# First stages of a transformer layer: weight loads, constants and job order rearranged

## The edit

1. The small constants (biases, scales, a 4x4 identity) come in one load, the identity and the mask in another; before there were ten loads.
2. Wk and Wv are loaded as float32 on the queue that also loads x, in eight pieces of 1 MB, and ScalarE casts them to bfloat16. Before, GpSimd's queue cast them on the way in. Its first two loads of Wq now wait for the sixth cast.
3. In the first stage V jobs still stand before K jobs. In the others they go in turn, V, K, V, K, and the norms KN of a stage move from the first V job of the next stage to its first K job.
4. The 16 Q jobs of a part come inside the following stage: the first four in turn with its V jobs, then the other twelve, then its K jobs. In the last part they stand at the end as before.
5. The copy of a core's own tokens on GpSimd stands behind the last K job of a stage, no longer behind the last V job.

```diff
     for r in range(NCH):
-        big = [("V", r, t4) for t4 in range(4)] + [("K", r, g) for g in range(4)]
...
+        vs = [(("V", r, i), []) for i in range(4)]
+        ks = [(("K", r, i), []) for i in range(4)]
         if r == 0:
+            big = vs + ks
...
+        elif r % 4 == 0:
+            s = r // 4 - 1
+            qs = [(("Q", s, h), []) for h in range(16)]
+            big = [x for pair in zip(vs, qs) for x in pair] + qs[4:] + ks
+            for t, (_, inside) in zip(nxt, vs + ks):
+                inside.append((7, t))
+            vs[0][1].append((13, ("KN", r - 1, 0)))
+            qs[1][1].append((8, ("CK", s, 0)))
+            for g in range(3):
+                qs[4 * g + 4][1].append((12, ("QN", s, g)))
+                qs[4 * g + 5][1].append((8, ("CQ", s, g)))
+            ks[0][1].append((13, ("QN", s, 3)))
+            ks[1][1].append((13, ("CQ", s, 3)))
         else:
-            for i, t in enumerate(nxt):
-                inside[i].append((7, t))
-        if r and r % 4 == 0:
-            inside[0].append((13, ("QN", r // 4 - 1, 3)))
-            inside[1].append((13, ("CQ", r // 4 - 1, 3)))
-        elif r:
-            inside[0].append((13, ("KN", r - 1, 0)))
-        jobs += list(zip(big, inside))
-        if r % 4 == 3:
...
-            jobs += [(("Q", s, h), inside[h]) for h in range(16)]
+            big = [x for pair in zip(vs, ks) for x in pair]
+            for t, (_, inside) in zip(nxt, big):
+                inside.append((7, t))
+            ks[0][1].append((13, ("KN", r - 1, 0)))
+        jobs += big
...
         def sync_program(e):
             e.dma_start(out=xb[0][:], in_=x_in[0:128, :]).then_inc(s_x_ld[0], 16)
-            e.dma_start(out=ident_f[:], in_=ident_in[:, :]).then_inc(s_id, 16)
-            for j in range(1, 6):
+            e.dma_start(out=idm_f[:], in_=idm_in[:, :]).then_inc(s_id, 16)
+
+            def load_wkv(i):
+                src = wv if i < 4 else wk
+                e.dma_start(out=wst[i][:], in_=src[:, 2048 * (i % 4):2048 * (i % 4 + 1)]
+                            ).then_inc(s_wst[i % 6], 16)
...
+            for i in range(4):
+                load_wkv(i)
+            load_x(1)
+            load_wkv(4)
+            load_x(2)
+            e.dma_start(out=cst[:], in_=cst_in[:, :]).then_inc(s_const, 16)
+            load_wkv(5)
+            load_x(3)
             e.dma_start(out=ktab[:], in_=ktab_in[0]).then_inc(s_ktab, 16)
+            for i in range(6, 8):
+                e.wait_ge(s_wkv, i - 5)
+                load_wkv(i)
+            load_x(4)
+            load_x(5)
             for j in range(6, 8):
                 e.wait_ge(s_xn, j - 5)
...
         def gpsimd_program(e):
-            for i in range(4):
-                e.dma_start(out=wvb[:, 2048 * i:2048 * (i + 1)],
-                            in_=wv[:, 2048 * i:2048 * (i + 1)]).then_inc(s_wv_ld[i], 16)
-            for i in range(4):
-                e.dma_start(out=wkb[:, 2048 * i:2048 * (i + 1)],
-                            in_=wk[:, 2048 * i:2048 * (i + 1)]).then_inc(s_wk_ld[i], 16)
...
+            e.wait_ge(s_wkv, 6)
             e.dma_start(out=wqb[0][:], in_=wq[:, 0]).then_inc(s_wq_ld[0], 16)
             e.dma_start(out=wqb[1][:], in_=wq[:, 1]).then_inc(s_wq_ld[1], 16)
...
+            def cast_wkv(i):
+                e.wait_ge(s_wst[i % 6], 16 * (i // 6 + 1))
+                dest = wvb if i < 4 else wkb
+                e.activation(out=dest[:, 2048 * (i % 4):2048 * (i % 4 + 1)], in_=wst[i][:],
+                             func=AF.Identity).then_inc(s_wkv, 1)
+
             root(0)
+            cast_wkv(0)
...
+                        if a == 0:
+                            for i in range(1, 4):
+                                cast_wkv(i)
...
+                        if a == 0:
+                            cast_wkv(4 + b)
```

More of the change, by code:

```diff
@@ L43, in job_order @@
     for r in range(NCH):
-        big = [("V", r, t4) for t4 in range(4)] + [("K", r, g) for g in range(4)]
         nxt = [("T", 4 * (r + 1) + i // 2, i % 2) for i in range(8)] if r + 1 < NCH else []
-        inside = [[] for _ in range(8)]
+        vs = [(("V", r, i), []) for i in range(4)]
+        ks = [(("K", r, i), []) for i in range(4)]
         if r == 0:
+            big = vs + ks
             for i in range(3):
-                inside[i] = [(3, ("T", i + 1, 0)), (9, ("T", i + 1, 1))]
+                vs[i][1].extend([(3, ("T", i + 1, 0)), (9, ("T", i + 1, 1))])
@@ L50, in job_order @@
             for i in range(4):
-                inside[4 + i] = [(4, nxt[2 * i]), (10, nxt[2 * i + 1])]
-        else:
-            for i, t in enumerate(nxt):
-                inside[i].append((7, t))
-        if r and r % 4 == 0:
-            inside[0].append((13, ("QN", r // 4 - 1, 3)))
-            inside[1].append((13, ("CQ", r // 4 - 1, 3)))
-        elif r:
-            inside[0].append((13, ("KN", r - 1, 0)))
-        jobs += list(zip(big, inside))
-        if r % 4 == 3:
[L62 to L68, removed]
-            jobs += [(("Q", s, h), inside[h]) for h in range(16)]
+                ks[i][1].extend([(4, nxt[2 * i]), (10, nxt[2 * i + 1])])
+        elif r % 4 == 0:
[11 more added lines that the diff above has]
+            ks[1][1].append((13, ("CQ", s, 3)))
+        else:
+            big = [x for pair in zip(vs, ks) for x in pair]
+            for t, (_, inside) in zip(nxt, big):
+                inside.append((7, t))
+            ks[0][1].append((13, ("KN", r - 1, 0)))
@@ L70, in job_order @@
+        jobs += big
+    qs = [(("Q", 3, h), []) for h in range(16)]
+    qs[0][1].append((12, ("KN", 15, 0)))
+    qs[1][1].append((8, ("CK", 3, 0)))
+    for g in range(3):
+        qs[4 * g + 4][1].append((12, ("QN", 3, g)))
+        qs[4 * g + 5][1].append((8, ("CQ", 3, g)))
+    jobs += qs
     for o in range(16):
@@ L240, in build_program @@
     wo = nc.dram_tensor("wo_t", [128, 16, 2048], F32, kind="ExternalInput").ap()
[L241 to L244, removed]
+    cst_in = nc.dram_tensor("cst", [128, 148], F32, kind="ExternalInput").ap()
     wg_d = nc.dram_tensor("wg8", [128, 44, 2048], U8, kind="ExternalInput").ap()
@@ L247, in build_program @@
     wd_d = nc.dram_tensor("wd8", [128, 16, 44 * 128], U8, kind="ExternalInput").ap()
-    sg_t = nc.dram_tensor("sg_t", [128, 44], F32, kind="ExternalInput").ap()
-    su_t = nc.dram_tensor("su_t", [128, 44], F32, kind="ExternalInput").ap()
-    sd_t = nc.dram_tensor("sd_t", [128, 16], F32, kind="ExternalInput").ap()
     ktab_in = nc.dram_tensor("ktab", [16, 128, 1024], F32, kind="ExternalInput").ap()
     qtab_in = nc.dram_tensor("qtab", [4, 128, 1024], F32, kind="ExternalInput").ap()
-    mask_in = nc.dram_tensor("mask", [128, 128], F32, kind="ExternalInput").ap()
-    ident_in = nc.dram_tensor("ident", [128, 128], F32, kind="ExternalInput").ap()
+    idm_in = nc.dram_tensor("idm", [128, 256], F32, kind="ExternalInput").ap()
     out = nc.dram_tensor("out", [16, 128, OWN], F32, kind="ExternalOutput").ap()
@@ L302, in build_program @@
     QT = R3 + NSLOT * (4096 + 4128)
[L304 to L310, removed]
+    cst = take("cst_s", [128, 148], F32)
+    bqs, bks, bvs, bos = cst[:, 0:16], cst[:, 16:20], cst[:, 20:24], cst[:, 24:40]
+    sgs, sus, sds, id4 = cst[:, 40:84], cst[:, 84:128], cst[:, 128:144], cst[0:4, 144:148]
     ident_bf = take("ident_bf", [128, 128], BF16)
-    id4 = take("id4", [4, 4], F32)
     maskb = take("maskb", [128, 2, 64], BF16)
@@ L335, in build_program @@
     xe = [at(f"xe{i}", R3 + 8192 * i, [128, D], F32) for i in range(4)]
-    ident_f = at("ident_f", R3 + 32768, [128, 128], F32)
-    mask_f = at("mask_f", R3 + 33280, [128, 128], F32)
+    idm_f = at("idm_f", R3 + 32768, [128, 256], F32)
+    WST = [QT, QT + 8192, QT + 16384, R2, R2 + 8192, R2 + 16384, QT, QT + 8192]
+    wst = [at(f"wst{i}", WST[i], [128, 2048], F32) for i in range(8)]
     xbuf = [xb[0], xb[1]] + xe + [xb[j % 2] for j in range(6, 64)]
@@ L376, in build_program @@
         s_vones = sem("v_ones")
-        s_wk_ld = [sem(f"wk_ld{i}") for i in range(4)]
-        s_wv_ld = [sem(f"wv_ld{i}") for i in range(4)]
+        s_wst = [sem(f"wkv_ld{i}") for i in range(6)]
+        s_wkv = sem("wkv_cast")
         s_x_ld = [sem(f"x_ld{i}") for i in range(2)]
@@ L474, in sync_program @@
             e.dma_start(out=xb[0][:], in_=x_in[0:128, :]).then_inc(s_x_ld[0], 16)
-            e.dma_start(out=ident_f[:], in_=ident_in[:, :]).then_inc(s_id, 16)
-            for j in range(1, 6):
-                e.dma_start(out=xbuf[j][:], in_=x_in[128 * j:128 * (j + 1), :]).then_inc(
-                    s_x_ld[1] if j == 1 else s_xe_ld[j - 2], 16)
-            e.dma_start(out=mask_f[:], in_=mask_in[:, :]).then_inc(s_const, 16)
-            e.dma_start(out=bqs[:], in_=bq_t[:, :]).then_inc(s_const, 16)
@@ L481, in sync_program @@
-            e.dma_start(out=bks[:], in_=bk_t[:, :]).then_inc(s_const, 16)
-            e.dma_start(out=id4[:], in_=ident_in[0:4, 0:4]).then_inc(s_const, 16)
```

(57 more changed lines are left out.)

## What the kernel has to compute

```python
xn = _layernorm(x, axis=-1)
x = x + _L0_attn_ref(xn, Wq, bq, Wk, bk, Wv, bv, Wo, bo) \
      + _L0_ffn_ref(xn, wq_gate, s_gate, wq_up, s_up, wq_down, s_down)
# attention: q = xn @ Wq + bq ; k = xn @ Wk + bk ; v = xn @ Wv + bv ; rope(q, k)
#            softmax(causal(q @ k.T / sqrt(128))) @ v, then @ Wo + bo
# feed-forward: gate = silu(qlinear(xn)); up = qlinear(xn); qlinear(gate * up)
#            qlinear: W = (uint8 weight - 128) * scale per output row
```

## Where the time went without the edit

| | us |
|---|---|
| median of 3 runs | 4191.3 (4184.17 to 4193.08) |
| the profiled execution | 4195.62 |
| span of its slowest core | 4194.0 |
| TensorE matmuls busy in the span | 3882.0 (93%) |
| ScalarE busy | 1474.6 (35%) |
| VectorE busy | 1423.7 (34%) |
| GpSimd busy | 423.4 (10%) |

### Its profile

How to read it: one execution, slowest core, us unless ns; L and a number is a source line. 1 busy time by engine, 2 the same in 40 slices (tenths; PEclk the granted TensorE clock), 3 DMA queues, 4 the chain that set the end, 5 groups by cost and what they waited for, 6 DMA issues and landing times.

```text
span 4194.0 us, 66783 instructions; the slowest of 8 cores (4170.3 to 4194.0 us)
## 1 busy us (share of the span) xinstructions
PE 3882.0 (93%) x25236; PEld 2055.6 (49%) x25236; DVE 1423.7 (34%) x1999; ACT 1474.6 (35%) x1778; POOL 423.4 (10%) x974
## 2 busy tenths in 40 slices
PE   4768888999999999999997799999999999999998
PEld 2324444555566655666664344444444444444443
DVE  5755674555444333210111122222222222222221
ACT  1213335666677777888883000101000010010000
POOL 0002222222211111110110000000000000000000
PEclk8889899999999999999998899999999999999999
DMA  7463345334433144424425411111132211111222
GB/s 177 133 154 88 115 121 101 113 100 130 80 93 102 49 115 102 124 62 112 102 67 101 108 40 36 41 37 53 51 107 85 96 41 39 37 41 40 85 87 81
DMA packets 223648, 361.29 MB, mean 86 GB/s; under 512 B 97640, under 2 KB 134760, under 8 KB 215144
## 3 DMA queue, kind: packets, MB, share of 16 engines
q1 hardware_dynamic: 203240, 285.70, 23.3%
q0 software_dynamic: 20096, 71.31, 9.2%
HBM read 346.40 MB, written 65.08 MB: 98 GB/s over the span
## 4 chain that ended last, share of the span: by engine, by line
PE 81%; DVE 7%; DMA 6%; issue 3%; SPq 1%; ACT 1%; POOL 0%; DVEq 0%; ACTq 0%; POOLq 0%
PE P L1048 15%; PE P L1056 14%; PE P L1200 14%; PE P L1099 11%; PE P L1079 10%; PE P L1157 4%; PE P L1179 4%; PE P L1170 4%; PE P L1152 3%; DMA wqb<-wq_t 3%; DMA xt<-x_ownT 2%; DVE stats L718 1%; PE P L1146 1%; DVE t L776 1%; PE P L1160 1%
## 5 line engine op out<-in xcount | busy, mean ns | idle before, releaser
L986 ACT ACTIVATE ptb<-P,ccol 128x1024 bf16<-128x1024 f32 (+7 forms) x1280 | 1218.0, 964 | 570.5 <-PE P L1079 488.1
L1099 PE MATMUL P<-vring,ptb 128*128 128x129 bf16 x8704 | 711.1, 221 | 36.3 <-DVE attb L811 22.4
L1099 PEld LDWEIGHTS P<-vring,ptb 128*128 128x128 bf16 x8704 | 592.6, 98 | 279.4 <-issue 66.4
L1079 PE MATMUL P<-qt,kring 128*128 128x512 bf16 (+7 forms) x2560 | 671.5, 344 | 1.7 <-ACT ptb L986 1.0
L1028 ACT ACTIVATE fgo<-P,sgs 128x512 f32<-128x512 f32 x176 | 120.9, 687 | 1509.2 <-PE P L1048 1509.2
L1048 PE MATMUL P<-xnf,wgb 128*128 128x512 bf16 x2816 | 624.9, 380 | 8.9 <-DVE ost L912 8.4
L1056 PE MATMUL P<-xnf,wub 128*128 128x512 bf16 x2816 | 622.1, 379 | 0.0
L1200 PE MATMUL P<-gu,wdb 128*128 128x512 bf16 x2816 | 608.1, 379 | 0.0
L1048 PEld LDWEIGHTS P<-xnf,wgb 128*128 128x128 bf16 x2816 | 275.7, 98 | 343.9 <-issue 13.8
L1056 PEld LDWEIGHTS P<-xnf,wub 128*128 128x128 bf16 x2816 | 275.7, 98 | 332.1
L1200 PEld LDWEIGHTS P<-gu,wdb 128*128 128x128 bf16 x2816 | 275.6, 98 | 332.2
(11 more groups left out here) (78 smaller groups left out, 2031.0 us busy)
## 6 DMA issues: line engine op xcount, KB each, us to landing
xb<-x_perm SPq DMA_DIRECT2D x60, 1024.0 KB, 5.8
wqb<-wq_t POOLq DMA_DIRECT2D x64, 512.0 KB, 6.0
wg<-wg SPq DMA_DIRECT2D x88, 256.0 KB, 2.8
wu<-wu SPq DMA_DIRECT2D x88, 256.0 KB, 3.1
wd<-wd SPq DMA_DIRECT2D x32, 704.0 KB, 6.8
vring<-v_scr SPq DMA_DIRECT2D x40, 516.0 KB, 7.5
kring<-kt_scr SPq DMA_DIRECT2D x40, 512.0 KB, 5.2
wob<-wo_t POOLq DMA_DIRECT2D x32, 512.0 KB, 7.5
```

Of the source, the lines that this page charges most:

```text
L986: e.activation(out=ptb[i % 4][:, :, c0:512], in_=SB[i % 2][:, :, c0:512], func=AF.Exp, scale=EXPS, bias=ccol[:, h:h + 1]).then_inc(s_p, 1)
L1079: mm = e.matmul(out=SB[i % 2][:, t, c0:512], lhsT=kring[n % NSLOT][:, kt * 128:(kt + 1) * 128], rhs=qt[:, h * 512 + c0:(h + 1) * 512], sta ...
L1099: mm = e.matmul(out=AVQ[:, qi, 0:129], lhsT=ptb[i % 4][:, t, qi * 128:(qi + 1) * 128], rhs=vring[n % NSLOT][:, kt, :], start=(p == 0 and t ...
```

## A guess before measuring

The prediction took waits between the engines to bound the kernel up to about 300 us, then a nearly always busy TensorE. Its terms, 20 + 16 + 4 + 5 = 45 us saved, gave 4146 us, range 4122 to 4173.

## Timing with the edit

New time over old: 0.9931, so faster.

| | before | after |
|---|---|---|
| median of all executions, us | 4191.3 | 4163.1 |
| ratio to before | | 0.9931 (95% interval 0.9916 to 0.9946) |
| the profiled execution, us | 4195.62 | 4166.84 |
| span of its slowest core, us | 4194.0 | 4165.3 |
| first K job begins, us (core 3) | 67.47 | 67.10 |

The kernel is 28 us faster, 0.7%. It lies in the range that was forecast, but 17 us above the point.

The account below looks back on a forecast made before the run.

Parts of the forecast that it names:

- 20 us here: Stages one to three: K and V in turn and norms two jobs later save 6 to 7 us each, 20 us.
- the one on the first Q jobs: First Q jobs, waiting 30.3 us for weights: V jobs between the first four save 16 us, the clock 4 us.
- the 16 us: First four Q jobs: a V job between two fills the wait for Q weights, saving 16 us.
- The 4 us: Stretch of the first Q jobs: 4 us from the clock, granted at 0.76 there against 0.91 before it.
- The start, counted as zero: Start, up to the first K job: merged constants help, uncast weights go ahead of the V store; zero us.
- The feared case: Single queue delivers later, K starts some 20 us later, waits in stages only move: about 4205 us; slower given 0.05.
- Attention, 5 us forecast: Later Q stages and norms, under attention: they wait less, saving 5 us.

## Afterwards

### Why the sum came out at 28 us and not at 45

**The measured gain comes from the stages before attention.** A stage computes V and K of 512 tokens in four V jobs and four K jobs of 16 matmuls; then the norms sum the squares of K, which VectorE has to supply. With K and V jobs in turn and the norms one job later, the norms of the fourth stage began at 226.8 us where they had begun at 245.1 (mean of the 8 cores): 18.3 us earlier, and 20.3 in a second profile of the changed kernel. With the norms put back by one job they began at 238.0, so taking turns gives 7 us and the later norms 11. The prediction had 20 us here, from the wait for the squares (34.5 us in five waits before, 6.1 in three after). It was right in size and in mechanism, though it had the norms two jobs later and the diff sets them one job later. TensorE's idle time was not work that VectorE lacked the time for, since VectorE's busy time rose from 44.2 to 53.3 us of 60 in these stages; it was VectorE's work coming in a lump right ahead of the job that needed it.

**The step that failed is the one on the first Q jobs.** It said: a V job between two Q jobs fills the gap in which the next Q weights load, 16 us, and 4 us more by the clock. The first half of that came true: on core 3 the weight waits between the fourth norms and attention were 16.7 us before the change and none is left, and in the first 460 us they fell from 30.2 to 8.4. What the step left out is that a V job needs more than its operands. Its result must leave through one of two buffers, by a store on SyncE's queue, and this is just the moment at which SyncE issues the first five pairs of ring loads, which bring finished K and V into the buffers of attention. The store of the first V tile, evicted at 230.3 us, was issued at 259.9 and landed at 277.3; the third tile waited for that buffer, and the fourth V job stood 23.1 us. With the Q jobs ahead of the V jobs as before the change, and everything else changed, the kernel took 0.9926 of the time before (0.9889 to 0.9963), against 0.9931. Attention then ended 3.7 us later on the mean of the 8 cores (2196.9 against 2193.2 us), but 4.8 us earlier on the four cores of the second die. As it stands the mixing brings nothing that these runs can tell from zero, where 20 us were forecast.

**That the order of one queue makes this wait was shown by two runs.** With the four V stores on ScalarE's queue the fourth V job waited 1.1 us instead of 23.1, though the next V eviction then waited for an x tile behind the same ring loads, and attention began 12 us earlier. With four of the five pairs of ring loads issued behind the V stores neither wait was there, and attention began 22.5 us earlier on core 3 than in the changed kernel run beside it. Of these, 9.3 us had been lost again by the end of the first unit of attention, 7.4 of them as waits for Q weights (11.3 instead of 3.9 us). The slowest core gained 6 us.

These runs also show that the 16 us were lost rather than never there. Compared with the run without mixing, attention ended 14.8 us earlier with the V stores on ScalarE's queue (2182.1 against 2196.9 us, mean of 8 cores, run beside it; 6.0 us on the second die alone), and 16.6 us earlier with the later ring loads (2180.3 us, not run beside it). The size stays open within these figures.

The Trainium skill says in "DMA: Bandwidth & Descriptors", section "Issuing engines are not separate DMA queues", that starting transfers from several engines saves only the sequencer's issue time, since all run on the same 16 DMA engines. The trace agrees for the bulk: ring loads issued later on SyncE's queue came back as waits for the Q weights, which GpSimd issues. For a short store behind long loads the measurement says more: on SyncE's queue the V stores took up to 17.4 us from issue to landing besides some 30 us in line, on ScalarE's own queue 4.6 to 10.4 us.

**The clock.** The 4 us were to come from a denser stretch ahead of attention. It did not get denser: the granted clock from 240 to 300 us was 0.77, against 0.76 before. Where the ring loads stood behind the V stores and the 23 us wait was gone, the clock came: 0.92 from 225 to 273 us (start and end, length, busy time of TensorE, its weight loads, VectorE, ScalarE and GpSimd with their counts, granted clock, DMA share, GB/s):

```profile
225.00:273.00 48.00, 39.57 (x182) 16.63 (x180) 27.56 (x48) 4.33 (x9) 3.25 (x6) 0.92 0.84 194
```

These 48 us hold nearly the work that the changed kernel does in 71 us on the same core, at a clock of 0.77:

```profile
225.00:296.00 71.00, 43.84 (x185) 18.10 (x183) 28.20 (x48) 4.82 (x10) 3.32 (x7) 0.77 0.78 186
```

TensorE's busy time is 4.3 us shorter, with three matmuls fewer: the size forecast for the clock, once the new wait is gone.

**The start, counted as zero, was zero.** The first K job of core 3 began at 67.47 us before and 67.10 after. With the old loads and the new order the first scores came at 298.9 us on the mean of the cores, against 298.6. The weights arrive as float32 in front of the V stores, and the wait of the first K job for an eviction fell from 17.3 to 6.5 us because the V jobs of the first stage themselves ended later, at 60.6 instead of 50.2 us. The feared case, K starting 20 us later, did not come about.

**Attention, 5 us forecast.** Without mixing, attention begins 23.2 us earlier than before the change and ends 29.8 us earlier, so 6.6 us are saved in it.

The start of the kernel, the stages and attention were compared on one execution of each kernel. On the mean of the 8 cores the end of attention comes 33.5 us earlier: 23.2 us ahead of attention (18 to 22 of them up to the fourth norms), 6.6 in it, both measured without mixing, and 3.7 by the mixing, which the second die does not confirm. The spans of the cores are 29.7 us shorter on their mean and the medians differ by 28.2; where the few microseconds behind attention went is not shown, and in the second profile of the changed kernel (34.0 us at the end of attention, 34.9 in the spans) they are not missing. So the forecast of 45 us was too high by about the 20 us of the first Q jobs. That the result still lay in the range is owed to the width of the range. The later copy of a core's own tokens stood in every run, so its part is not shown.

### What to carry to other kernels

Before a job is moved into another's waiting time, list what it needs at its end as well as at its start: the buffer, the store, and what stands ahead of that store on the same queue at the new place. A burst of loads that nobody needs yet is put behind the short stores and loads that the next jobs wait for, and one looks afterwards what the burst then meets. Where one engine waits for work that another does in a lump, the jobs that make this work can be alternated with jobs that don't, and its consumer set one job later; here the two steps were worth about 7 and 11 us.

### What the runs showed of the hardware

- SyncE's issue instructions are not free in a burst: a ring load of K took 0.32 us to issue as the first of the burst and 4.1 to 6.2 us as the next ones (those of V between them 0.4 to 0.7), an x load 7.3 us and the V store behind them 9.1 us. The wait of a store is therefore partly not in the transfer but ahead of its issue and in it.
- After the wait of 23.09 us seven matmuls of 512 columns took 3.14 us; seven such matmuls after a wait of 1.08 us, in the run with the later ring loads, took 1.67 us. The granted clock was 0.50 in the first of these stretches and 1.00 in the second: the two clock levels, 1.2 and 2.4 GHz. A wait of this length costs more than its own time, and the forecast had no term for that:

```profile
278.43 3.14 PE L1180 MATMUL P<-wvb,xnT 128*128 128x512 bf16 x7 [23.09 <-DVE vst L865]
```

```profile
253.73 1.67 PE L1182 MATMUL P<-wvb,xnT 128*128 128x512 bf16 x7 [1.08 <-ACT kb L1017]
```
